# Ranking edges with TensorE products instead of VectorE scans in a graph network kernel

### What is the reference?

```python
# x: [3125, 256]; src, dst: [50000], values 0..3124
edge_index = jnp.stack([src, dst]); edge_index_t = jnp.stack([src, dst], axis=1)
x = _layernorm(x + _L0_gnn_ref(x, edge_index, ...))      # attention over edges, sums by target (dst)
x = _layernorm(x + _L1_gnn_ref(x, edge_index_t, ...))    # three message-passing layers, sums by source (src)
x = _layernorm(x + _L2_gnn_ref(x, edge_index, ...))      # attention with 8 heads, sums by target
x = _layernorm(x + _L3_gnn_ref(x, edge_weight, src, dst))

# _L3: a 256x256 matrix from one rotation per edge, applied strictly in the order of the edges
def step(mat, t):
    i, j, theta = t
    ri, rj = mat[i], mat[j]
    mat = mat.at[i].set(cos(theta) * ri - sin(theta) * rj)
    return mat.at[j].set(sin(theta) * ri + cos(theta) * rj), None
mat, _ = jax.lax.scan(step, eye(256), (src, dst, edge_weight)); out = x @ mat.T
```

### What does the change do?

Both sorts are done together, in 12 groups of 25 blocks. VectorE makes 25 masks of a group as bf16 (`masks`). TensorE counts each block over the 128 partitions' columns, accumulating in one bank (`counts`: 25 matmuls 128x392). VectorE turns the counts into tiles and offsets (`totals`, `places`), with one small product for the base of each group (`bases`). Then TensorE makes for each block a rank of every edge in PSUM, from the mask times a triangular matrix plus a broadcast row of offsets (`ranks`: 2 matmuls of 392 columns a block), and VectorE copies it under the mask (`picks`: one predicated copy a block, mask read as int16). The counting pass, the second f32 mask pass and the running sum are gone. The order of work on VectorE and the three scatters stays as it was. The tables of tiles come from small products too, without the trip through DRAM.

```diff
-def sort_prepare(dve, K, B, s):
...
+def sort_groups(sorts):
+
+    groups = []
+    for q in range(2):
+        for g in range(sorts[q]["SB"] // GB):
+            groups.append((q, g, (g + 1) * GB == sorts[q]["SB"]))
+    return groups
+
+
+def sort_vector(dve, K, B, sorts, s, sems):
+
+    C = B["C"]
+    Z, laterb, sel, A, O, few, shift, rowt = (C[n] for n in "Z laterb sel A O few shift rowt".split())
+    i_t, tf, place, here, incl, excl, vi, wi, W, ni, ind, bs = (B[n] for n in
+                                                                "i_t tf splace here incl excl vi wi W ni ind bs".split())
+    full, low, high = [P, RT], slice(0, 64), slice(64, P)
+    groups = sort_groups(sorts)
+    link = linker(dve, s["chain5"])
+
+    link(dve.memset(Z[:, :], 0.0))
+    link(dve.memset(Z[:, 63:64], 1.0))
+    link(dve.memset(Z[:, 127:128], 1.0))
+    link(dve.tensor_copy(laterb[:, :], K["later"][:, :]))
+    link(dve.tensor_tensor(sel[:, :], K["identb"][:, 0:64], K["identb"][:, 64:P], ALU.add))
+    for g in range(2):
+        link(dve.tensor_copy(A[:, g * 64:(g + 1) * 64], K["later"][:, 0:64]))
+    link(dve.tensor_scalar(O[:, :], K["col"][:, 0:1].broadcast_to([P, P]), 64.0, None, ALU.is_lt))
+    link(dve.tensor_scalar(few[:, :], K["col"][:, 0:1].broadcast_to([P, 32]), float(GB), None, ALU.is_lt))
+    link(dve.tensor_scalar(shift[:, :], K["col"][:, :], 64.0, -32768.0, ALU.is_lt, ALU.mult))
+    dve.wait_ge(s["iota"], 3)
+    link(dve.tensor_copy(rowt[:, :], B["it"][:, :]))
+    dve.sem_inc(s["consts"], 1)
+
+    for q, t in zip(sorts, sems):
+        link(dve.tensor_scalar(i_t[:, :], q["key"][:, :], q["W"].bit_length() - 1, None, ALU.logical_shift_right))
+        link(dve.tensor_copy(q["blk"][:, :], i_t[:, :]))
+        link(dve.tensor_scalar(i_t[:, :], q["key"][:, :], q["W"] - 1, None, ALU.bitwise_and))
+        link(dve.tensor_copy(q["rawrec"][:, :, 0], q["other"][:, :]))
+        link(dve.tensor_copy(q["rawrec"][:, :, 1], i_t[:, :]))
+        if q["away"] is not None:
+            dve.memset(q["padrec"][:, :, 0], q["away"]).then_inc(t["pads"], 1)
+        else:
+            dve.tensor_copy(q["padrec"][:, :, 0], K["i_col"][:, :].broadcast_to([P, q["T"]])).then_inc(t["pads"], 1)
+        dve.memset(q["padrec"][:, :, 1], -1).then_inc(t["pads"], 1)
+
+    def masks(n):
+        q, g, last = groups[n]
+        for i in range(GB):
+            dve.tensor_scalar(here[:, n % 2, i, :], sorts[q]["blk"][:, :], float(g * GB + i), None,
+                              ALU.is_equal).then_inc(s["here"], 1)
+
+    def totals(n):
+        dve.wait_ge(s["ct"], n + 1)
+        ct, tl = B["ct"][n % 2], B["tl"]
+        link(dve.tensor_tensor_scan(incl[:, :], K["ones"][:, 0:1].broadcast_to(full), ct[:, 0:RT], 0.0, ALU.mult, ALU.add))
+        link(dve.tensor_scalar(ni[:, 0:1], incl[:, RT - 1:RT], float(P - 1), None, ALU.add))
+        link(dve.tensor_scalar(ni[:, 1:2], ni[:, 0:1], 7, None, ALU.logical_shift_right))
+        dve.tensor_copy(tl[:, n:n + 1], ni[:, 1:2]).then_inc(s["tl5"], 1)
+        link(dve.tensor_tensor(excl[:, :], incl[:, :], ct[:, 0:RT], ALU.subtract))
+        dve.sem_inc(s["ctread"], 1)
+
+    def places(n):
+        dve.wait_ge(s["base"], n + 1)
+        link(dve.tensor_scalar(bs[:, 0:1], B["ps_b"][:, n:n + 1], float(P), None, ALU.mult))
+        link(dve.tensor_tensor(B["cum"][:, n:n + 1], B["ps_b"][:, n:n + 1], B["tl"][:, n:n + 1], ALU.add))
+        link(dve.tensor_scalar(vi[:, :], excl[:, :], bs[:, 0:1], None, ALU.add))
+        link(dve.tensor_scalar(wi[low, :], vi[low, :], 8, 8, ALU.logical_shift_right, ALU.logical_shift_left))
+        link(dve.tensor_scalar(wi[high, :], vi[high, :], 255, None, ALU.bitwise_and))
+        dve.tensor_scalar(W[:, :], wi[:, :], shift[:, 0:1], None, ALU.add).then_inc(s["W"], 1)
+
+    def picks(n):
+        for i in range(GB):
+            k = n * GB + i
+            dve.wait_ge(s["rank"], k + 1)
+            if k:
+                dve.wait_ge(s["put"], k)
+            dve.copy_predicated(place[:, :], here[:, n % 2, i, :].bitcast(I16), B["rank"][k % 3][:, 0:RT]).then_inc(s["put"], 1)
+
+    def done(n):
+        q = groups[n][0]
+        S, t, T = sorts[q], sems[q], sorts[q]["T"]
+        dve.wait_ge(s["put"], (n + 1) * GB)
+        link(dve.tensor_scalar(i_t[:, :], place[:, :], 32768.0, None, ALU.add))
+        link(dve.tensor_scalar(S["placei"][:, :], i_t[:, :], P - 1, None, ALU.bitwise_and))
+        link(dve.tensor_scalar(tf[:, :], S["placei"][:, :], float(T), None, ALU.mult))
+        link(dve.tensor_scalar(S["placei"][:, :], i_t[:, :], 7, None, ALU.logical_shift_right))
+        link(dve.tensor_tensor(S["placei"][:, :], S["placei"][:, :], tf[:, :], ALU.add))
+        dve.sem_inc(t["placed"], 1)
+        first, wide = n + 1 - S["SB"] // GB, -(-T // P) * P
+        parts = [(0, 512)] + ([(512, wide - 512)] if wide > 512 else [])
+        for at, size in parts:
+            for m in range(first, n + 1):
+                if B["made"][0] >= 2:
+                    dve.wait_ge(s["counted"], B["made"][0] - 1)
+                dve.tensor_scalar(ind[:, B["made"][0] % 2, 0:size], rowt[:, at:at + size], B["cum"][:, m:m + 1], None,
+                                  ALU.is_ge).then_inc(s["ind"], 1)
+                B["made"][0] += 1
+        dve.wait_ge(s["counted"], B["made"][0])
+        for k, (at, size) in enumerate(parts):
+            link(dve.tensor_scalar(S["brow"][:, at:at + size], B["ps_c"][k][0:1, 0:size], float(S["SB"] - 1), None, ALU.min))
+        link(dve.tensor_copy(S["trow"][:, :], S["brow"][:, 0:T]))
+        dve.sem_inc(t["tiles"], 1)
+
...
+    masks(0)
+    link(dve.memset(place[:, :], 0.0))
+    for n in range(len(groups)):
+        totals(n)
+        if n + 1 < len(groups):
+            masks(n + 1)
+        places(n)
+        picks(n)
+        if groups[n][2]:
+            done(n)
+
...
+def sort_tensor(pe, K, B, sorts, s, sems):
+
+    C = B["C"]
+    Z, laterb, sel, A, O, few = (C[n] for n in "Z laterb sel A O few".split())
+    here, W, ind, tl, ps_b = (B[n] for n in "here W ind tl ps_b".split())
+    groups = sort_groups(sorts)
+    counted = [0]
+
+    def counts(n):
+        if n >= 2:
+            pe.wait_ge(s["ctread"], n - 1)
+        for i in range(GB):
+            pe.wait_ge(s["here"], n * GB + i + 1)
+            mm = pe.matmul(B["ct"][n % 2][:, 0:RT], Z[:, 63 - i:63 - i + P], here[:, n % 2, i, :], start=(i == 0),
+                           stop=(i == GB - 1))
+        mm.then_inc(s["ct"], 1)
+
+    def bases(n):
+        first = n - groups[n][1]
+        pe.wait_ge(s["tl5"], n + 1)
+        mm = pe.matmul(ps_b[:, n:n + 1], A[:, :], tl[:, n:n + 1], start=True, stop=(n == first), skip_group_check=True)
+        for m in range(first, n):
+            mm = pe.matmul(ps_b[:, n:n + 1], O[:, :], tl[:, m:m + 1], start=False, stop=(m == n - 1), skip_group_check=True)
+        mm.then_inc(s["base"], 1)
+
+    def ranks(n):
+        pe.wait_ge(s["W"], n + 1)
+        for i in range(GB):
+            k = n * GB + i
             if k >= 3:
+                pe.wait_ge(s["put"], k - 2)
+            out = B["rank"][k % 3][:, 0:RT]
+            pe.matmul(out, laterb[:, :], here[:, n % 2, i, :], start=True, stop=False)
+            pe.matmul(out, sel[:, i:i + 1].broadcast_to([P, P]), W[:, :], start=False, stop=True).then_inc(s["rank"], 1)
+
+    def blocks(n):
+        S = sorts[groups[n][0]]
+        first, wide = n + 1 - S["SB"] // GB, -(-S["T"] // P) * P
+        parts = [(0, 512)] + ([(512, wide - 512)] if wide > 512 else [])
+        for k, (at, size) in enumerate(parts):
+            for m in range(first, n + 1):
+                pe.wait_ge(s["ind"], counted[0] + 1)
+                pe.matmul(B["ps_c"][k][0:32, 0:size], few[:, :], ind[:, counted[0] % 2, 0:size], start=(m == first),
+                          stop=(m == n), skip_group_check=True).then_inc(s["counted"], 1)
+                counted[0] += 1
+
+    pe.wait_ge(s["consts"], 1)
+    counts(0)
+    for n in range(len(groups)):
+        bases(n)
+        if n + 1 < len(groups):
+            counts(n + 1)
+        ranks(n)
+        if groups[n][2]:
+            blocks(n)
...
+        psa, psv, psy = pb("psa", [P, 512]), pb("psv", [P, 512]), pb("psy", [P, 512])
...
+        B.update(
+            C=dict(Z=sb("Z", [P, 191], BF16), laterb=sb("laterb", [P, P], BF16), sel=sb("sel", [P, 64], BF16), A=sb("A", [P, P]),
+                   O=sb("O", [P, P]), few=sb("few", [P, 32], BF16), shift=sb("shift", [P, 1]), rowt=sb("rowt", [P, 640])),
+            it=sb("it", [P, 640], I32), i_t=sb("i_t", full, I32), tf=sb("tf", full), splace=sb("place", full),
+            here=sb("here", [P, 2, GB, RT], BF16), incl=sb("incl", full), excl=sb("excl", full), vi=sb("vi", full, I32),
+            wi=sb("wi", full, I32), W=sb("W", full, BF16), ni=sb("ni", [P, 2], I32), ind=sb("ind", [P, 2, 512], BF16),
+            bs=sb("bs", [P, 1]), tl=sb("tl", [P, NG]), cum=sb("cum", [P, NG]), made=[0],
```

(44 more changed lines are left out.)

### What did one profiled run look like?

The page is one execution under the profiler, slowest core; times in us unless marked ns, Lnnn a source line. Parts: engine busy times, 40 slices in busy tenths (PEclk is TensorE's granted clock), DMA queues, the critical chain, the costliest instruction groups (busy, mean ns, idle before and its releaser), DMA issues. The chain is left out here.

```text
span 9175.8 us, 179386 instructions
## 1 busy us (share of the span) xinstructions
PE 4686.7 (51%) x60555; PEld 3812.3 (42%) x60555; DVE 5141.2 (56%) x12108; ACT 1224.6 (13%) x2828; POOL 4296.5 (47%) x3974
## 2 busy tenths in 40 slices
PE   0000000078853455476767676776767667445552
PEld 0000000066642344256666556666566666323331
DVE  7996000067766344646655455655455554557767
ACT  0000000012210111011111111111011111122220
POOL 5887777700000555225655245655155553066640
PEclk9999999999975555589889889999889999755555
DMA  0000000000011333245553155551355541133320
GB/s 24 3 1 1 1 1 1 1 0 0 0 25 31 99 101 101 60 136 161 158 151 98 40 164 157 159 155 51 99 154 160 151 133 25 26 92 98 98 71 29
DMA packets 708568, 691.58 MB, mean 75 GB/s; under 512 B 234981, under 2 KB 589355, under 8 KB 708165
## 3 DMA queue, kind: packets, MB, share of 16 engines
q0 software_dynamic: 227328, 446.06, 18.1%
q1 hardware_dynamic: 480846, 240.51, 9.5%
HBM read 766.03 MB, written 77.58 MB: 92 GB/s over the span
## 5 line engine op out<-in xcount | busy, mean ns | idle before, releaser
L1642 POOL DMA_INDIRECT kvring<-kvtab,oth x1776 | 1845.0, 1039 | 1599.6 <-PE ea_psg L1704 884.7
L1042 POOL DMA_INDIRECT e_hg<-htab,oth_d x992 | 991.3, 999 | 2099.2 <-issue 1679.1
L1693 PE MATMUL ea_pss<-ea_qb,ea_kT 128*128 128x128 f32 x7104 | 1182.1, 303 | 0.0
L1693 PEld LDWEIGHTS ea_pss<-ea_qb,ea_kT 128*128 128x128 f32 x7104 | 1099.2, 221 | 31.2 <-issue 0.2
L1704 PE MATMUL ea_psg<-ea_mix,kvring 128*64 128x64 f32 x14208 | 584.7, 240 | 875.0 <-DVE ea_mix L1805 847.0
L1763 DVE TENSOR_TENSOR acc<-ea_psg,acc 128x64 f32 x1776 | 398.9, 225 | 1118.3 <-remote 1005.8
L1704 PEld LDWEIGHTS ea_psg<-ea_mix,kvring 128*64 128x64 f32 x14208 | 522.4, 151 | 974.9 <-issue 670.3
L1169 PE MATMUL e_psg<-e_Em,e_hg 128*32 128x32 f32 x15872 | 568.3, 244 | 444.4 <-issue 404.6
L1737 ACT ACTIVATE ea_kT<-ea_pst 128x512 f32<-128x512 f32 x888 | 481.9, 595 | 2185.1 <-remote 1368.1
L1169 PEld LDWEIGHTS e_psg<-e_Em,e_hg 128*32 128x32 f32 x15872 | 436.6, 145 | 631.4 <-issue 533.5
L240 POOL DMA_INDIRECT steps<-or_rec,or_rplacei x392 | 568.1, 1449 | 136.1 <-issue 136.1
(11 more groups left out here) (506 smaller groups left out, 8474.3 us busy)
## 6 DMA issues: line engine op xcount, KB each, us to landing
ea_qb<-qtab SPq DMA_DIRECT2D x1776, 64.0 KB
qtab<-at_qst SPq DMA_DIRECT2D x75, 512.0 KB, 3.3
kvring<-kvtab,oth POOLq DMA_INDIRECT x1776
e_stack<-ohtab SPq DMA_DIRECT2D x744, 32.0 KB
kvtab<-at_kvst SPq DMA_DIRECT2D x75, 256.0 KB, 2.7
e_hg<-htab,oth_d POOLq DMA_INDIRECT x992
ea_mk<-mtab SPq DMA_DIRECT2D x444, 3.0 KB
htab<-Hd SPq DMA_DIRECT2D x2, 3200.0 KB, 11.7
```

The lines of the kernel that those rows point to most:

```text
L1042: pool.indirect_dma_start(out=hg[:, b % RING, u, :], out_offset=None, in_=htab, in_offset=bass.IndirectOffsetOnAxis(ap=oth[:, b * 4 + u:b ...
L1642: pool.indirect_dma_start(out=kv[:, b % R, u, :], out_offset=None, in_=kvtab, in_offset=bass.IndirectOffsetOnAxis(ap=oth[:, b * QB + u:b * ...
L1693: mm = pe.matmul(ps_s[r % 2][:, u, k * 2 * HN:(k + 1) * 2 * HN], kT[:, r % 2, u, k, :], qb[:, r, u, :], start=False, stop=True, skip_group ...
```

### How fast was the old version?

| | |
|---|---|
| time, median of 3 | 9176.36 us |
| profiled execution | 9177.63 us, span 9175.8 us |
| VectorE busy | 5141.2 us (56%) |
| TensorE busy (matmul) | 4686.7 us (51%) |
| GpSimd busy | 4296.5 us (47%) |
| scatters of `steps`, `d`, `s` (GpSimd, 392 each) | busy 568.1, 404.9, 413.4 us, mean 1449, 1033, 1054 ns |
| VectorE from 100 to 800 us | busy 687.6 of 700 us |
| TensorE from 800 to 1600 us | 302 matmuls, busy 46.7 of 800 us |
| TensorE from 2000 to 2400 us | 4562 matmuls, busy 337.4 of 400 us |
| last scatter, start of the fast stretch of the loop | about 1845 us, 1860 us |

### Faster or slower?

Run time stayed within half a per cent, up by 0.36%.

The changed kernel takes 9215.0 us, median of 39 runs (9183.55 to 9253.66), beside 9181.44 us for the kernel before (39 runs). The ratio is 1.0036, 95% interval 1.0027 to 1.0045: slower by 0.36%, some 33 us. The profiled execution took 9212.11 us, span 9210.3 us.

A forecast was written before the change was run, and what follows sets the result against it. The prediction took GpSimd's three scatters, 67 to about 1845 us, to set the end of the first phase. It added 35 us for later scatters and 35 us for lost head start to 9176: about 9250 us, range 9020 to 9330.

The forecast's parts named there:

- the chain that sets the end: Before 1850 us: GpSimd's three scatters run unbroken from 67 to about 1845 us; VectorE's sorts only slow them.
- Slow TensorE: Sorts beside scatters: 900 new matmuls at 2.8 us each, weight load included, only some 180 done while `steps` is scattered.
- The waits forecast: GpSimd without scatters: from about 570 to 645 us for sort d, then some 190 us for sort s.
- The strongest way to the other side: TensorE beside scatters: slow supply belongs to the rotations only, so about 9050 us; chance of faster 0.41.
- Interference: VectorE's sorts slowing GpSimd's scatters before 1850 us: would fall from about 210 us to 100 if TensorE kept pace.
- The sum: Whole kernel: 9176 + 35 + 35, about 9250 us, taken for the likeliest case.
- The first term: End of GpSimd's last scatter: about 1880 us instead of 1845, adding 35 us.
- the second term: Rotation loop beside the scatters: loses one batch of its slow head start, some 30 us, added as 35.
- The chances: Whole kernel: 0.41 for faster, 0.10 for within 0.5%, 0.49 for slower.

### Why was the prediction right in its mechanism and wrong in its size?

**Main cause.** The new sorts need 900 bf16 matmuls, and some 410 of them run beside GpSimd's indirect DMAs, where TensorE is slowed: a block of two rank matmuls and one copy takes 5.60 us instead of 0.70. The sorts end at about 1350 us instead of 804, so GpSimd, whose scatters set the end of the first phase, waits 69.0 us for the one sort and 171.2 us for the other. That is 240 us lost, against 195 us less of GpSimd's busy time (1386.4 to 1191.1 us in the three lists), since VectorE disturbs it less, and 12 us less of other idle time. Sum: 33 us, and the last scatter does start at 1872.5 instead of 1839.7 us. With the scatters held back until the sorts were done, the new sorts took 352 us, the old ones 717, and the changed kernel was 410 us faster than the old one treated the same way (9445.58 against 9855.7 us).

**Which part bounds the time.** The prediction took GpSimd's scatters, from 67 to 1845 us, for the chain that sets the end, and VectorE's old sorts for a disturbance of it. Right. With each rank product of the changed kernel cut into two halves GpSimd's two waits grew by 54 us, and the last scatter and the end of the rotation loop both came 55 us later.

**Slow TensorE.** The step was: the matmuls of the rotation loop ran at 2.8 us each beside the scatters, and so will those of the sorts. Right in kind. The waits forecast were 75 us (570 to 645 us) and about 190 us; measured were 69.0 and 171.2. The strongest way to the other side, that only the rotations are slow, fell: it would have given 9050 us. The size per matmul was right too for the rank products, two in 5.60 us. The counting products did not fit it: the first of a group ran at full speed (13 in 4.40 us from 278.4 us on) and the next ones at 1.40 us each.

**Interference.** This is what the old sorts on VectorE cost the scatters: about 210 us by the forecast, 100 left had the sorts kept pace. In the changed kernel VectorE is idle nearly all the time beside the scatters, and those of `steps` cost 1014 ns on average instead of 1449, 170 us less in this list alone. With the old sorts kept but the scatters held back behind them it was 1017 ns, so the old sorts were the cause. The Trainium skill, page "SBUF — State Buffer", section "SBUF: two separate sides", says that GpSimd cannot write the descriptors of its DMAs while VectorE runs an operation in a two-port mode, which holds the port pair that they share. The trace agrees as far as VectorE's work holds the scatters up: beside the old sort a scatter took 1.56 us, beside small VectorE operations 0.96. Whether the operations of the sort are of that kind no run shows.

**The sum.** It was 9176 us and 35 us for the later scatters and 35 us for the lost head start of the rotation loop, written as 9250 us. The first term measured 33 us, in part by luck. The forecast's own steps (`steps` to 570 us, sort `d` to 645, its list 510 us, 190 us of waiting, a last list of the same 510 us) end at 1855 us and not at the 1880 it wrote, and the lists in fact took 521 us each. Nor did its terms fill the old stretch: 1176 x 1.27 us and 210 us are 1704 us, the stretch is 1772, and the missing 68 are mainly a slower pace late in it (1.40 us a scatter in the last list).

The step that failed is the second term, the head start. The loop only runs fast once the scatters are over; what it does before is its head start. It had copied its matrix 4 times by the end of the scatters before and once after. It makes 128 copies in the some 790 us behind the scatters, 6.2 us each, so three fewer cost 19 us. Measured: the last copy is at 2697.0 instead of 2646.6 us, 50 us later, of which 33 are the scatters and 17 the head start, half of the 35. With 19 us in its place the sum gives 9230 us. I had priced it as one batch, written 30 us and added 35, where the trace of before had the 4 copies to count.

Another 14 us was given back behind the phase: the first gather of the edge stage is 48 us later, the end 34.5 us. The attention over edges, whose code is the same, took 3640 us instead of 3660 between its first gather and its last product. On the chip of the experiments it was again shorter with the new sorts and the scatters held back (3718 us) than with the old sorts and the same wait (3757), but three kernels with the new sorts differ there by 18 us among themselves (3700 to 3718). Each of these is a single profile, and no run isolates why; whether it belongs to the change stays open.

**The chances.** Slower by over 0.5% got 0.49 and within 0.5% only 0.10. With the head start counted, +50 us is 0.55%, at the very edge, so far more belonged on "within 0.5%".

### What carries over to other kernels?

Before work goes from one engine to another, look at how the receiving engine fares in that very stretch, not at what it does elsewhere: here the trace of the kernel before had short rotation matmuls with long "issue" gaps beside the scatters (302 matmuls in 800 us), which told that TensorE was slow there although it had little to do. Keep TensorE's instruction count small beside a long run of indirect DMAs, or place the work where GpSimd issues none. And when a producer feeds a list in order, count the time to each hand-over, not only the total of both engines.

### What did the runs show of the hardware?

- Beside back-to-back indirect DMAs from GpSimd, gathers or scatters, rows come in steps of 0.70 us: 5.60 us for a block of 2 matmuls and 2 weight loads, 11.20 us for 4 and 4, 1.40 us for a counting matmul with its load. Why a rank matmul costs twice a counting one is not shown. Beside plain DMAs at twice the rate there is no such step.
- The slow pace starts late and ends late. The first 25 counting products ran in 6.77 us from 77.3 us on, ten microseconds after the first scatter (67.1 us). Full speed came back 27 us after the last scatter of a list, and 14 us after the last gather.
- VectorE is caught by it too, once both engines work: 20 masks ran in 4.26 us, the next ones came one per 1.40 us (283.06, 284.45, 285.86 us). Its old sort, with TensorE idle, was not, at some 0.62 us an operation.
- GpSimd's own small register move ahead of each scatter took 29 ns in the old kernel's first list and 700 ns (median) where nothing ran beside the scatters; the pace of scatters goes from 1.28 to 1.40 us within a run. This looks like a supply of instructions that all engines share. It was not isolated. The Trainium skill, page "Advanced Engine Details and Errata", section "ISA Cache", says that an engine's instruction cache has lines of 256 instructions. No run here shows whether the loading of such lines is what is slow: from 100 to 560 us of the changed kernel the two instruction queues moved 8 packets, while in each group of 25 blocks one block after the other came late by the same 5 us.
- The granted clock fell from 1.00 to 0.50 (the lower level, 1.2 GHz) once the slowed sorts had begun, and the matmul records went from 0.34 to 0.51 us. Beside 5.60 us a block this is nothing.
